# An attention and mixture-of-experts kernel: the gathered rows of an expert block turned by DMA in the mixed loop

## The chip, the cores and the metric

The kernel runs on one core of one Trainium2 chip. The metric is the device time of one execution in microseconds (us); three runs of the kernel before are shown, and their median is what a change is held against. The core's engines are TensorE (PE), VectorE (DVE), ScalarE (ACT) and GpSimd (POOL); SyncE (SP) issues most of the DMAs. Each works through its own stream of instructions in order, and semaphores tie the streams together.

## The reference

The input x has 64 batches of 256 rows of 1024 numbers, the context 64 batches of 256 rows of 256. All are float32. First comes attention with 32 query heads on 8 shared key heads of 32 numbers, the context being both keys and values, and then a mixture of 8 experts of which each row uses two:

```python
x = x + attention(layernorm(x), ctx, ctx)
xf = layernorm(x).reshape(16384, 1024)
top, ids = top_k(xf @ router_w.T, 2)
w = softmax(top)
rows = xf[order // 2]                  # the 32768 (row, expert) pairs, sorted by expert
gate, up = split(ragged_dot(rows, w1.T, counts))     # 2 x 704 columns
y = ragged_dot(silu(gate) * up, w2.T, counts)        # back to 1024
x = x + sum over the two experts of (y * w)
```

## The kernel before, in words

Every matrix product that matters is made of float16 parts: a number is split into a high and a low part, and three products (high by high, high by low, low by high) are summed in PSUM.

The program has three stages. `prepare_weights` splits and turns the experts' weights and stores them. `fuse` is the mixed loop: it runs over the 64 batches in steps and works on several batches at once (the layer norm and turned keys of batch i, the turned queries, maxima and first scores of batch i - 1, the last scores and the sums of batch i - 2, the second layer norm of batch i - 3, the router of batch i - 4), and from step 13 on also on one expert block of 512 gathered rows, block m = i - 13. There are 55 such blocks. `run_experts` computes what rows are left in blocks of 256.

A step is cut into eight parts k = 0 to 7, and each part into eight places; at each place PE does its share of the block's 400 expert products (`piece`), between the attention's instructions. Of the 400, 264 are up products (`up_product`, eleven groups of 24, into `e_y` from the turned rows `xT`, in the trace `e_xt`); they end in part 5. The other 136 are down products (`down_product`, eight groups of 17). Nothing is scheduled by a planner: the order is the order in which each engine's `iteration` is written. Steps 0 to 5 and the last ones are unrolled; the middle runs in loops whose body is two steps, and the loop with experts makes 24 passes (steps 14 to 61).

While block m is in its down products, the rows of block m + 1 are brought in. POOL gathers them from DRAM in four pieces of 128 rows (`gather`, line 1139) into `xg` (`e_xg`), which has room for two pieces; a row is 2048 float16 numbers, the high parts and then the low parts. Each piece must then be turned, so that the 1024 columns lie on partitions: PE transposes 128 by 128 squares, eight squares to a group, into the one PSUM bank `TR` (`turn_rows`, line 796), and DVE copies the group to `xT` (`rows_in`, line 1491). A piece has two groups, a block eight; each stands just ahead of a group of down products (`experts` on PE, `turns` on DVE). `TR` also serves the turned queries (line 744), keys (line 778) and normed rows (line 762), so each turn first waits until the one before it has been copied out. The semaphores are `turned` (PE to DVE and to the next gather) and `x_there` (DVE to PE).

SP's queue in a step loads the down weights (`load_w2`), the eleven up weights in a ring of four (`load_w1`, line 591), the residual (`load_xres`, line 570), the context and x (lines 563 and 558), stores the normed rows and the residual rows (lines 649 and 658), and in each odd part copies two rows of maxima, which DVE has just made, into the queries (`max_rows`, line 577); the scores of that batch wait for them. Steps 12 to 66 turn a block's rows; in steps 12 to 64 of these SP also has maxima rows in part 7.

Two further waits touch this: ACT scales the down products into `rows` (`weigh`, line 1054), whose two buffers come free when POOL's adding scatter (`add_rows`, line 1151) has landed; and the exponents (`exps`, lines 964 and 965) stand behind `weigh` in ACT's stream, while the scores use one PSUM bank, so that a score waits for the exponents of the one before.

Of the kernel before, what the change touches and what calls it, by code (L numbers as in the profile page):

```python
# [5 lines left out]
P = 128  # L6
# [14 lines left out]
LAG = 13  # L21
# [323 lines left out]
def fuse(nc, x, ctx_in, x1, xn_parts, slots, w1_parts, w2_parts, scales, router_parts, router_scale, ident,  # L345
# [29 lines left out]
    with ExitStack() as ctx:  # L375
# [106 lines left out]
        turned, x_there = sem("e_turned"), sem("e_x_there")  # L482
# [58 lines left out]

        def turns(at_):

            return [(f - UPS) // ROW for f in piece(at_) if f >= UPS and (f - UPS) % ROW == 0]
# [6 lines left out]
        def _(sp):  # L551
# [59 lines left out]

            load_x(0)
# [3 lines left out]
            def iteration(i, par, fused):  # L616
                m, m1 = i - LAG, i - LAG + 1
                now, soon = live(m, fused), live(m1, fused)
                for k in range(8):
# [15 lines left out]
                    if soon and k == 5:  # L635
                        load_w1(m1, 1, e1)
                        load_w1(m1, 2, e1)
                    if k == 5 and on(i - 1):
                        load_xres(i - 1, 1 - par)
# [11 lines left out]
                    if k == 6 and on(i + 1):  # L651
                        load_ctx(i + 1, 1 - par)
                    if k == 7 and on(i + 1):
                        load_x(i + 1)
# [6 lines left out]
                    if k % 2 == 1 and on(b):  # L661
                        max_rows(b, p)

# [5 lines left out]
        def _(pe):  # L669
# [56 lines left out]
            def turn_q(i, k, par, fused):  # L726
                b, j = i - 1, k // 2
                if k % 2 == 1 or not on(b):
                    return
                if j == 0:  # L730
                    pe.wait_ge(n["q_low"], b * 2 + 2)
                    pe.wait_ge(n["k_there"], b * 2 + 2)
                    if live(i - LAG, fused):
                        pe.wait_ge(x_there, (i - LAG + 1) * GR)
                elif j == 3 and live(i - LAG + 1, fused):
                    pe.wait_ge(x_there, (i - LAG + 1) * GR + 3)
                elif j < 3 and on(i - 4):
                    pe.wait_ge(n["x2_there"], (i - 4) * 4 + 2 * j)
                else:
                    pe.wait_ge(n["q_there"], b * 4 + j)  # L740
                for hp in range(4):
                    for c in range(2):
                        head = 8 * j + 2 * hp
                        last = pe.transpose(TR[:, 2 * hp + c, :],
                                            qsrc[:, 1 - par, c, head:head + 2, :].rearrange("p a b -> p (a b)"),
                                            ident16[:, :])
                last.then_inc(n["q_turned"], 1)

            def turn_x(i, k, fused):
# [5 lines left out]
                if k in (0, 2) and on(i - 1):  # L755
                    pe.wait_ge(n["q_there"], (i - 1) * 4 + (k // 2 + 1))
                elif k == 0:
                    pe.wait_ge(x_there, (i - LAG + 1) * GR)
                else:
                    pe.wait_ge(n["x2_there"], b * 4 + k)  # L760
# [5 lines left out]
            def turn_k(i, k, fused):  # L766
# [4 lines left out]
                if live(i - LAG + 1, fused):  # L771
                    pe.wait_ge(x_there, (i - LAG + 1) * GR + (4 if tt == 0 else 7))
                elif tt == 1:
# [6 lines left out]

            def turn_rows(i, g):

                m1, c, part = i - LAG + 1, g // 2, g % 2
                pe.wait_ge(xg_in[c % 2], m1 * 32 + 16 * (c // 2 + 1))
                if g == 0 and on(i - 1):
                    pe.wait_ge(n["q_there"], (i - 1) * 4 + 3)
                elif g == 0:
                    pe.wait_ge(n["x2_there"], (i - 4) * 4 + 4)
                elif g == 3 and on(i - 1):
                    pe.wait_ge(n["q_there"], (i - 1) * 4 + 4)  # L790
                elif g in (4, 7) and on(i):
                    pe.wait_ge(n["k_there"], i * 2 + (1 if g == 4 else 2))
                else:
                    pe.wait_ge(x_there, m1 * GR + g)
                for t in range(HT):
                    last = pe.transpose(TR[:, t, :], xg[:, c % 2, part * H + t * P:part * H + (t + 1) * P],
                                        ident16[:, :])
                last.then_inc(turned, 1)
# [58 lines left out]
            def up_product(m, mpar, f):  # L857
# [3 lines left out]
                if r == 0:  # L861
                    if t == 0:
                        pe.wait_ge(x_there, m * GR + GR)
# [40 lines left out]
            def experts(i, at_, par, fused):  # L904
                m = i - LAG
                for f in piece(at_):
                    if f >= UPS and (f - UPS) % ROW == 0 and live(m + 1, fused):
                        turn_rows(i, (f - UPS) // ROW)
# [201 lines left out]
        def _(pool):  # L1110
# [20 lines left out]
            def gather(m1, slot, c):  # L1131
# [5 lines left out]
                at_least(pool, turned, m1 * GR + 2 * (c - 1))  # L1137
# [65 lines left out]
            def iteration(i, par, fused):  # L1203
                m, m1 = i - LAG, i - LAG + 1
                now, soon, before = live(m, fused), live(m1, fused), live(m - 1, fused)
                for k in range(8):
# [12 lines left out]
                    if k == 2 and soon:  # L1219
                        gather(m1, par, 1)  # L1220
                    if k == 6 and now:
# [10 lines left out]
                    if k == 5 and soon:  # L1232
                        gather(m1, par, 2)
# [14 lines left out]
        def _(dve):  # L1248
# [239 lines left out]
            def rows_in(m1, g):  # L1488
                c, part = g // 2, g % 2
                dve.wait_ge(turned, m1 * GR + (g + 1))  # L1490
                dve.tensor_copy(xT[:, part, :, c * P:(c + 1) * P], TR[:, :, :]).then_inc(x_there, 1)

# [37 lines left out]
            def experts(i, at_, par, fused):  # L1530
# [10 lines left out]
                if live(m + 1, fused):  # L1541
                    for g in turns(at_):
                        rows_in(m + 1, g)
# [508 lines left out]
```

## Time and profile before

| | us |
|---|---|
| three runs | 9312.05, 9311.87, 9307.5 |
| median | 9311.87 |
| span of the profiled execution (no other time of it is listed) | 9311.8 |
| weights, 0 to 410 | 410 |
| steps without experts, 410 to 1270 | 860 |
| mixed steps with turns, 1270 to 7980 | 6710 |
| end of the loop and the remaining blocks | 1331.8 |

The page gives, for one execution, the busy time of each engine, a strip of 40 equal slices, the DMA queues and their issues, and the costliest groups of instructions by line of the kernel. The views behind it are asked for a stretch of time: a timeline of one engine's instructions, groups by line, who waited for whom. A row of a timeline names the start in us, the duration, engine, line and operation, the tile written, the tiles read, the shape and how many in a row; in brackets stands how long the engine was idle before it and what it waited for. Products overlap in PE's pipeline, so the step from one start to the next, and not the duration, is what a product takes of the stream.

### The profile page before, as it was taken

Reading aid. Unit: us, or ns where it says so; the run is one execution under the profiler, and the core shown is the slowest. Engines: PE = TensorE matmul, PEld = TensorE weight load, DVE = VectorE, ACT = ScalarE, POOL = GpSimd, SP = SyncE. Lnnn points to the kernel's source line nnn. Section 1 sums busy time; section 2 is a strip of 40 time slices with the busy share of each in tenths; the row PEclk is TensorE's granted clock in tenths of the full one; section 3 lists DMA queues with packets and bytes.
Section 4 is the critical chain, followed back from the end, with each engine's and each line's share of the span. In section 5 each row is a group of like instructions: output and inputs, shape, how many; then the busy total and the mean of one; then the engine's idle time right before and its main releaser. Section 6 shows DMA issues by size and latency. Waiting matters only on the chain. (4 is left out here: it accounts for less than half of the span.)

```text
span 9311.8 us, 218433 instructions
## 1 busy us (share of the span) xinstructions
PE 8502.3 (91%) x75588; PEld 5017.4 (54%) x75588; DVE 6132.6 (66%) x12065; ACT 4563.2 (49%) x7066; POOL 3794.3 (41%) x4974
## 2 busy tenths in 40 slices
PE   4465679999999999999999999999999999899999
PEld 3333345555555555555555555555555555477777
DVE  7889987766777677677777766777776775222222
ACT  3476665555555555555555555555555554111111
POOL 0056654444444444444444444444444444111111
PEclk8666679999999999999999999999999999999999
DMA  9952125444444554444445444444444444466665
GB/s 365 345 192 105 60 96 149 146 144 136 145 140 138 147 148 144 144 137 145 139 142 148 142 145 134 150 136 140 148 146 144 145 132 145 141 239 243 244 243 189
DMA packets 477436, 1504.27 MB, mean 162 GB/s; under 512 B 94856, under 2 KB 115336, under 8 KB 476304
## 3 DMA queue, kind: packets, MB, share of 16 engines
q1 hardware_dynamic: 383280, 1203.45, 37.5%
q0 software_dynamic: 93152, 287.65, 12.6%
q8 instruction: 604, 9.90, 0.5%
q14 instruction: 400, 3.28, 0.1%
HBM read 1103.63 MB, written 407.16 MB: 162 GB/s over the span
## 5 line engine op out<-in xcount | busy, mean ns | idle before, releaser
L872 PE MATMUL e_y<-e_xt,e_w 128*128 128x512 f16 x14520 | 3524.7, 380 | 0.0
L1191 POOL TENSOR_TENSOR a_pl<-a_p,a_ph 128x512 f16<-128x512 f32 x1024 | 1288.0, 1259 | 2647.8 <-ACT a_ph L965 2647.2
L964 ACT ACTIVATE a_p<-a_sc,a_escale 128x512 f32<-128x512 f32 x1882 | 1296.8, 689 | 2080.9 <-PE a_sc L705 2008.4
L872 PEld LDWEIGHTS e_y<-e_xt,e_w 128*128 128x128 f16 x14520 | 1374.7, 98 | 1373.2 <-issue 20.7
L1357 DVE TENSOR_REDUCE a_nmax<-a_mx 128x2 f32<-128x512 f32 x2048 | 1402.5, 686 | 1049.6 <-PE a_mx L722 1038.5
L898 PE MATMUL e_y<-e_w,e_yt 128*128 128x512 f16 x7480 | 1863.7, 379 | 14.8 <-DVE e_yt L1520 14.8
L965 ACT ACTIVATE a_ph<-a_sc,a_escale 128x512 f16<-128x512 f32 x1882 | 1287.6, 684 | 0.0
L722 PE MATMUL a_mx<-a_ks,a_qs 96*128 96x256 f16 x4096 | 844.2, 290 | 247.1 <-DVE a_nmax L1357 245.9
L898 PEld LDWEIGHTS e_y<-e_w,e_yt 128*128 128x128 f16 x7480 | 698.7, 97 | 678.6 <-DVE e_yt L1520 39.9
L705 PE MATMUL a_sc<-a_qs,a_ks 128*128 128x512 f16 x1882 | 742.4, 394 | 99.0 <-ACT a_ph L965 69.1
L1371 DVE COPY a_qs<-a_tr 64x1024 f16<-64x1024 f16 (+1 forms) x1024 | 702.6, 686 | 174.8 <-issue 64.7
L722 PEld LDWEIGHTS a_mx<-a_ks,a_qs 96*128 96x128 f16 x4096 | 395.0, 102 | 741.0 <-DVE a_nmax L1357 327.2
L1883 PE MATMUL h_y<-h_xt,h_w 128*128 128x256 f16 x6600 | 731.4, 273 | 41.8 <-DVE h_prod L1965 40.9
L1378 DVE TENSOR_TENSOR a_pl<-a_p,a_ph 128x512 f16<-128x512 f32 x1024 | 756.3, 739 | 19.2 <-ACT a_ph L965 18.6
L1883 PEld LDWEIGHTS h_y<-h_xt,h_w 128*128 128x128 f16 x6600 | 645.2, 98 | 129.1 <-issue 46.9
L687 PE MATMUL a_pv<-a_v,a_ph 128*128 128x34 f16 x8192 | 682.0, 180 | 1.8 <-DVE a_att L1390 0.5
L691 PE MATMUL a_pv<-a_v,a_pl 128*128 128x34 f16 x8192 | 678.8, 179 | 0.0
L689 PE MATMUL a_pv<-a_v,a_ph 128*128 128x32 f16 x8192 | 678.3, 178 | 0.0
L687 PEld LDWEIGHTS a_pv<-a_v,a_ph 128*128 128x128 f16 x8192 | 648.3, 97 | 37.2 <-issue 11.1
L689 PEld LDWEIGHTS a_pv<-a_v,a_ph 128*128 128x128 f16 x8192 | 639.4, 97 | 5.3
L691 PEld LDWEIGHTS a_pv<-a_v,a_pl 128*128 128x128 f16 x8192 | 636.9, 97 | 0.0
L1164 POOL TENSOR_TENSOR a_xres<-a_att,a_xres 128x128 f32<-128x128 f32 x1024 | 586.0, 652 | 42.7 <-DVE a_att L1390 40.4
(211 smaller groups left out, 11208.5 us busy)
## 6 DMA issues: line engine op xcount, KB each, us to landing
e_w<-w_parts SPq DMA_DIRECT2D x935, 512.0 KB, 3.3
h_w<-w_parts SPq DMA_DIRECT2D x425, 512.0 KB, 6.6
w_parts<-w_parts SPq DMA_DIRECT2D x136, 512.0 KB, 4.8
a_x<-in_x SPq DMA_DIRECT2D x64, 1024.0 KB, 5.0
a_xres<-in_x SPq DMA_DIRECT2D x64, 1024.0 KB, 9.1
out<-a_xres SPq DMA_DIRECT2D x64, 1024.0 KB, 7.6
xn_parts<-a_xhl SPq DMA_DIRECT2D x64, 1024.0 KB, 11.0
xn_parts<-e_xg SPq DMA_DIRECT2D x56, 1024.0 KB, 13.5
```

The lines of the kernel that those rows point to most:

```text
L687: pe.matmul(PV[:, c, g, 0:D + 2], PH[:, kv % 2, g // 2, tt, cols], V1[:, vp, tt, kv, 0:D + 2], start=tt == 0, stop=False)
L689: pe.matmul(PV[:, c, g, 0:D], PH[:, kv % 2, g // 2, tt, cols], V1[:, vp, tt, kv, D + 2:2 * D + 2], start=False, stop=False)
L691: last = pe.matmul(PV[:, c, g, 0:D + 2], PL[:, kv % 2, g // 2, tt, cols], V1[:, vp, tt, kv, 0:D + 2], start=False, stop=tt == 1)
L722: last = pe.matmul(MX[:, q % 2, g2, :], QS[0:96, kv, g * S + half * P:g * S + half * P + P], KS[0:96, mp, kv, :], start=True, stop=True)
L872: last = pe.matmul(Y[:, bank, :], w1r[:, t % RING, h, pw, :], xT[:, px, h, :], start=r == 0, stop=r == 3 * HT - 1)
L898: last = pe.matmul(Y[:, bank, :], yT[:, py, t, c * P:(c + 1) * P], w2b[:, t, pw, half * (H // 2):(half + 1) * (H // 2)], start=r == 0, sto ...
L964: act.activation(PF[:, q, :], src, ACT.Exp, scale=escale[:, sp_:sp_ + 1])
L965: act.activation(PH[:, kv % 2, h, tt, :], src, ACT.Exp, scale=escale[:, sp_:sp_ + 1]).then_inc(n["exps"], 1)
L1191: pool.tensor_tensor(PL[:, kv % 2, q // 2, q % 2, :], PF[:, q, :], PH[:, kv % 2, q // 2, q % 2, :], ALU.subtract).then_inc(n["p_low"], 1)
L1357: dve.reduce_max(nmax[:, half, kv * G + 2 * gp:kv * G + 2 * gp + 2], MX[:, q % 2, :, :], AX.X, negate=True).then_inc(n["maxed"], 1)
L1378: dve.tensor_tensor(PL[:, kv % 2, q // 2, q % 2, :], PF[:, q, :], PH[:, kv % 2, q // 2, q % 2, :], ALU.subtract).then_inc(p_low2, 1)
L1883: last = pe.matmul(y1[:, bank, :], w1b[:, j, t, pw, :], xT[:, px, t, :], start=n == 0, stop=n == 3 * HT - 1)
```

## The change

In the mixed loop the gathered rows are no longer turned by PE and copied by DVE. SP issues a DMA transpose for each of the four pieces, from `xg` in SBUF to `xT` in SBUF: one instruction turns 128 rows of 2048 numbers, all sixteen squares. PE's `turn_rows`, DVE's `rows_in` and the semaphores `turned` and `x_there` go; two semaphores `x_turned`, one for each buffer of `xg`, take their place. The first up product of a block waits for both of them, and the third and fourth gather wait for the first and second transpose.

The diff, cut to its core (waits of the other turns on `x_there`, which go or become the wait that the turn has without experts, are left out):

```diff
-        turned, x_there = sem("e_turned"), sem("e_x_there")
+        x_turned = [sem("e_x_turned0"), sem("e_x_turned1")]
...
+            def turn_rows(m1, c):
+
+                if c == 0:
+                    at_least(sp, y1_there, m1 * FT)
+                sp.wait_ge(xg_in[c % 2], m1 * 32 + 16 * (c // 2 + 1))
+                settle(sp, sp_passed)
+                sp.dma_start_transpose(xT[:, :, :, c * P:(c + 1) * P].rearrange("p a t s -> p (a t) s"),
+                                       xg[:, c % 2, :]).then_inc(x_turned[c % 2], 16)
...
                     if soon and k == 5:
                         load_w1(m1, 1, e1)
                         load_w1(m1, 2, e1)
+                        turn_rows(m1, 0)
+                        turn_rows(m1, 1)
...
                     if k == 6 and on(i + 1):
                         load_ctx(i + 1, 1 - par)
+                    if soon and k == 6:
+                        turn_rows(m1, 2)
                     if k == 7 and on(i + 1):
                         load_x(i + 1)
...
                     if k % 2 == 1 and on(b):
                         max_rows(b, p)
+                    if soon and k == 7:
+                        turn_rows(m1, 3)
...
-            def turn_rows(i, g):
-
-                m1, c, part = i - LAG + 1, g // 2, g % 2
-                pe.wait_ge(xg_in[c % 2], m1 * 32 + 16 * (c // 2 + 1))
...
-                for t in range(HT):
-                    last = pe.transpose(TR[:, t, :], xg[:, c % 2, part * H + t * P:part * H + (t + 1) * P],
-                                        ident16[:, :])
-                last.then_inc(turned, 1)
...
                 if r == 0:
                     if t == 0:
-                        pe.wait_ge(x_there, m * GR + GR)
+                        for s in range(2):
+                            pe.wait_ge(x_turned[s], m * 32 + 32)
...
                 for f in piece(at_):
-                    if f >= UPS and (f - UPS) % ROW == 0 and live(m + 1, fused):
-                        turn_rows(i, (f - UPS) // ROW)
...
-                at_least(pool, turned, m1 * GR + 2 * (c - 1))
+                at_least(pool, x_turned[c % 2], m1 * 32 + 16 * (c // 2))
...
                     low_p(i, k, 1)
                     if k == 2 and soon:
                         gather(m1, par, 1)
+                    if k == 6 and soon:
+                        gather(m1, par, 2)
                     if k == 6 and now:
                         add_rows(m, 1 - par, 0)
...
-                    if k == 5 and soon:
-                        gather(m1, par, 2)
...
-            def rows_in(m1, g):
-                c, part = g // 2, g % 2
-                dve.wait_ge(turned, m1 * GR + (g + 1))
-                dve.tensor_copy(xT[:, part, :, c * P:(c + 1) * P], TR[:, :, :]).then_inc(x_there, 1)
```

How it moves instructions, at three places. SP's queue at the end of the loop's second step, from the context's load in part 6 to the jump back, before:

```order
L563 DMA a_ctx<-in_ctx 128x2x256
L32 REGISTER_ALU
L558 ISA [waits a_q_low]
L558 DMA a_x<-in_x 128x2x1024
L656 REGISTER_ALU
L658 ISA [waits a_x1_done]
L658 DMA out<-a_xres 128x2x1024
L575 REGISTER_ALU
L577 DMA a_qs<-a_mhl 1x8x256 [waits a_max_low]
L577 DMA a_qs<-a_mhl 1x8x256
```

and now (line 554 is the load of x, 667 the store of the rows, 573 the maxima rows):

```order
L614 DMA_TRANSPOSE e_xt<-e_xg 128x16x128 [waits e_xg_in0]
L32 REGISTER_ALU
L554 ISA [waits a_q_low]
L554 DMA a_x<-in_x 128x2x1024
L665 REGISTER_ALU
L667 ISA [waits a_x1_done]
L667 DMA out<-a_xres 128x2x1024
L571 REGISTER_ALU
L573 DMA a_qs<-a_mhl 1x8x256 [waits a_max_low]
L573 DMA a_qs<-a_mhl 1x8x256
L614 DMA_TRANSPOSE e_xt<-e_xg 128x16x128 [waits e_xg_in1]
```

The third transpose stands ahead of the load of x, and the fourth behind the last maxima rows; the first two (not in this piece) stand behind the last of the four up weights of part 5 and ahead of the residual load.

PE's stream at the end of the loop's first step, from the last group of down products to the first up product of the next block, before:

```order
L898 MATMUL e_y<-e_w,e_yt 128x512 x2
L792 REGISTER_ALU [waits e_xg_in1]
L796 MATMUL a_tr<-ident,e_xg 128x128 [waits a_k_there]
L796 MATMUL a_tr<-ident,e_xg 128x128 x7
L887 REGISTER_ALU
L898 MATMUL e_y<-e_w,e_yt 128x512 [waits e_weighed]
...
L744 MATMUL a_tr<-ident,a_qsrc 128x128 [waits e_x_there]
L744 MATMUL a_tr<-ident,a_qsrc 128x128 x7
...
L864 ISA [waits e_x_there]
...
L872 MATMUL e_y<-e_xt,e_w 128x512 [waits e_weighed]
```

and now (line 885 is the down product, 751 the queries' turn, 859 the up product):

```order
L885 MATMUL e_y<-e_w,e_yt 128x512 x2
L874 REGISTER_ALU
L885 MATMUL e_y<-e_w,e_yt 128x512 [waits e_weighed]
...
L751 MATMUL a_tr<-ident,a_qsrc 128x128 [waits a_k_there,a_q_low]
L751 MATMUL a_tr<-ident,a_qsrc 128x128 x7
...
L851 ISA [waits e_x_turned1,e_x_turned0]
...
L859 MATMUL e_y<-e_xt,e_w 128x512 [waits e_weighed]
```

The eight transposes are gone, and the wait ahead of the up product is now for the DMA transposes, behind the queries' turn.

POOL's stream in parts 5 and 6, before:

```order
L1164 TENSOR_TENSOR a_xres<-a_att,a_xres 128x128
...
L1139 DMA e_xg<-xn_parts,e_idx 128x2048 [waits e_turned]
...
L1191 TENSOR_TENSOR a_pl<-a_p,a_ph 128x512 [waits a_exps]
...
L1174 TENSOR_TENSOR a_qsrc<-a_x,a_qsrc 128x32x32 [waits a_q_high]
...
L1191 TENSOR_TENSOR a_pl<-a_p,a_ph 128x512 [waits a_exps]
...
L1151 DMA out<-e_rows,e_idx 16384x1024 [waits e_rows_out0,e_rows_out1]
...
L1139 DMA e_xg<-xn_parts,e_idx 128x2048 [waits e_turned]
```

and now (line 1124 is the gather, 1136 the adding scatter, 1176 the low parts of the exponents):

```order
L1149 TENSOR_TENSOR a_xres<-a_att,a_xres 128x128
...
L1176 TENSOR_TENSOR a_pl<-a_p,a_ph 128x512 [waits a_exps]
...
L1159 TENSOR_TENSOR a_qsrc<-a_x,a_qsrc 128x32x32 [waits a_q_high]
...
L1176 TENSOR_TENSOR a_pl<-a_p,a_ph 128x512 [waits a_exps]
...
L1124 DMA e_xg<-xn_parts,e_idx 128x2048 [waits e_x_turned0]
...
L1136 DMA out<-e_rows,e_idx 16384x1024 [waits e_rows_out0,e_rows_out1]
L1124 DMA e_xg<-xn_parts,e_idx 128x2048 [waits e_x_turned1]
```

The third gather has moved past three pieces of work and stands just ahead of the scatter.

## Rows read from the trace of the kernel before

**Rows 1.** The page's first part: busy time, share of the span, instructions.
```profile
PE 8502.3 (91%) x75588; PEld 5017.4 (54%) x75588; DVE 6132.6 (66%) x12065; ACT 4563.2 (49%) x7066; POOL 3794.3 (41%) x4974
```

**Rows 2.** Busy time by stretch: length, PE, PEld, DVE, ACT, POOL, clock, DMA, GB/s.
```profile
1270.00:7980.00 6710.00, 6549.98 (x58327) 3651.18 (x58328) 4726.19 (x9556) 3662.01 (x5552) 3110.29 (x4053) 0.99 0.48 143
```

**Rows 3.** PE's groups by line: busy us, mean ns, idle before and releasers.
```profile
L796 PE MATMUL a_tr<-ident,e_xg 128*128 128x128 f16 x3520 | 269.9, 220 | 6.1 <-DVE e_xt L1491 4.0 <-DVE a_qs L1371 2.1
```

**Rows 4.** DVE's groups by line, same columns.
```profile
L1491 DVE COPY e_xt<-a_tr 128x1024 f16<-128x1024 f16 x440 | 302.6, 688 | 200.2 <-PE a_tr L796 200.2
```

**Rows 5.** PE's timeline: a group of turns, two step starts.
```profile
4054.29 0.61 PE L796 MATMUL a_tr<-ident,e_xg 128*128 128x128 f16 x8
4054.74 0.38 PE L898 MATMUL e_y<-e_w,e_yt 128*128 128x512 f16 x1
...
4070.92 1.46 PE L872 MATMUL e_y<-e_xt,e_w 128*128 128x512 f16 x6
...
4192.42 0.39 PE L705 MATMUL a_sc<-a_qs,a_ks 128*128 128x512 f16 x1 [0.27 <-issue]
...
4193.21 1.46 PE L872 MATMUL e_y<-e_xt,e_w 128*128 128x512 f16 x6
```

**Rows 6.** PE's timeline: instructions that PE stopped for, 4085 to 4213.
```profile
4087.00 0.39 PE L722 MATMUL a_mx<-a_ks,a_qs 96*128 96x256 f16 x2 [0.28 <-DVE a_nmax L1357]
...
4152.93 0.39 PE L898 MATMUL e_y<-e_w,e_yt 128*128 128x512 f16 x1 [0.29 <-DVE e_yt L1520]
...
4196.55 0.39 PE L705 MATMUL a_sc<-a_qs,a_ks 128*128 128x512 f16 x1 [0.37 <-ACT a_ph L965]
...
4202.06 0.38 PE L805 MATMUL a_mi<-a_cmax,a_ones 128*128 128x1 f32 x2 [0.36 <-DVE a_cmax L1432]
...
4210.13 0.61 PE L722 MATMUL a_mx<-a_ks,a_qs 96*128 96x256 f16 x2 [3.05 <-DVE a_nmax L1357]
```

**Rows 7.** PE's waits, 1300 to 7900: us, times, longest.
```profile
PE a_mx L722 <- DVE a_nmax L1357: 67.5, 63, 3.3
```

**Rows 8.** SP's timeline of DMA issues, one step.
```profile
4065.54 1.38 SPq L577 DMA_DIRECT2D a_qs<-a_mhl  x2
...
4149.27 0.39 SPq L570 DMA_DIRECT2D a_xres<-in_x  x1
...
4156.57 1.38 SPq L577 DMA_DIRECT2D a_qs<-a_mhl  x2
...
4165.59 0.37 SPq L558 DMA_DIRECT2D a_x<-in_x  x1
4171.25 0.40 SPq L658 DMA_DIRECT2D out<-a_xres  x1
4187.26 1.37 SPq L577 DMA_DIRECT2D a_qs<-a_mhl  x2
```

**Rows 9.** POOL's timeline, part 6 of the same step.
```profile
4167.20 1.62 POOL L1151 DMA_INDIRECT out<-e_rows,e_idx  x1 [0.16 <-issue]
4169.12 0.99 POOL L1139 DMA_INDIRECT e_xg<-xn_parts,e_idx  x1 [0.30 <-issue]
```

**Rows 10.** DMA queues (packets, MB, share) and issues (KB each, us to landing).
```profile
q1 hardware_dynamic: 383280, 1203.45, 37.5%
...
e_w<-w_parts SPq DMA_DIRECT2D x935, 512.0 KB, 3.3
...
e_xg<-xn_parts,e_idx POOLq DMA_INDIRECT x220, 5.8
```

**Rows 11.** ACT's timeline at the end of the step.
```profile
4189.44 0.69 ACT L1054 ACTIVATE e_rows<-e_y,e_gate 128x512 f32<-128x512 f32 x1 [3.45 <-DMA out<-e_rows,e_idx]
...
4190.59 0.69 ACT L965 ACTIVATE a_ph<-a_sc,a_escale 128x512 f16<-128x512 f32 x1
```

**Rows 12.** Busy time by stretch, ahead of the second scatter; columns of rows 2.
```profile
4178.00:4185.00 7.00, 7.00 (x48) 3.87 (x47) 2.87 (x7) 3.54 (x7) 4.46 (x5) 1.00 0.01 3
```

**Rows 13.** Line 1151, the adding scatter, 1400 to 7600.
```profile
DMA to landing us min/median/max: 5.9/7.2/11.4
```

More of the change, by code:

```diff
@@ L540, in y2_ends @@
             return [(f - UPS) // ROW for f in piece(at_) if f >= UPS and (f - UPS) % ROW == ROW - 1]
-        def turns(at_):
-            return [(f - UPS) // ROW for f in piece(at_) if f >= UPS and (f - UPS) % ROW == 0]
         def wait_par(eng, sems, b, par, each=16):
@@ L732, in turn_q @@
                     pe.wait_ge(n["k_there"], b * 2 + 2)
[L733 to L736, printed above, removed]
                 elif j < 3 and on(i - 4):
@@ L756, in turn_x @@
                     pe.wait_ge(n["q_there"], (i - 1) * 4 + (k // 2 + 1))
-                elif k == 0:
-                    pe.wait_ge(x_there, (i - LAG + 1) * GR)
-                else:
+                else:
+                    if k == 0:
+                        pe.wait_ge(n["q_there"], 4 * B)
                     pe.wait_ge(n["x2_there"], b * 4 + k)
@@ L770, in turn_k @@
                 pe.wait_ge(n["k_low"], i + 1)
-                if live(i - LAG + 1, fused):
-                    pe.wait_ge(x_there, (i - LAG + 1) * GR + (4 if tt == 0 else 7))
-                elif tt == 1:
+                if tt == 1:
                     pe.wait_ge(n["k_there"], i * 2 + 1)
@@ L779, in turn_k @@
                 last.then_inc(n["k_turned"], 1)
-            def turn_rows(i, g):
-                m1, c, part = i - LAG + 1, g // 2, g % 2
-                pe.wait_ge(xg_in[c % 2], m1 * 32 + 16 * (c // 2 + 1))
[L785 to L794, printed above, removed]
-                for t in range(HT):
-                    last = pe.transpose(TR[:, t, :], xg[:, c % 2, part * H + t * P:part * H + (t + 1) * P],
-                                        ident16[:, :])
-                last.then_inc(turned, 1)
             def sum_ctx(i):
@@ L1540, in experts @@
                             low_of(m, t // 2)
-                if live(m + 1, fused):
-                    for g in turns(at_):
-                        rows_in(m + 1, g)
             def iteration(i, par, fused):
```

## The prediction

> **What bounds the kernel now.** I read the page's first two parts, then busy times by stage, then groups by line, then TensorE's waits, then the timelines of all engines over two steps of the mixed loop. The page has TensorE (PE) busy 91% of the span [rows 1]. The mixed loop lies between 1270 and 7980 us: there PE is busy 6550 of 6710 us, clock 0.99, while VectorE (DVE) is at 4726, ScalarE (ACT) at 3662, GpSimd (POOL) at 3110 and the DMA engines at 0.48 [rows 2]. So in this stage time is PE's stream of instructions, and what leaves that stream is gained unless PE waits for something new. One step lasts 121.7 us, from one issue of the last maxima rows to the next (4065.54 to 4187.26, rows 8).
>
> What is left of PE's idle time sits at the start of a step whose two-step loop body has just jumped back: there PE stops 0.37, 0.36 and 3.05 us for ACT and DVE, while the start of a step without that jump shows one stop of 0.28 [rows 6]. The largest entry of the waits list is the same one, 67.5 us over 63 stops for the maxima [rows 7].
>
> **The change part by part.** *Removed from PE:* 3520 transposes, 440 groups of eight [rows 3]. A group begins at 4054.29 and the next product at 4054.74, so it takes 0.45 us of the stream, though 0.61 is shown as its duration, since the end of the last one overlaps what follows [rows 5]. 440 x 0.45 = 198.0 us. The group also stood idle for 6.1 us before it (one bank shared by all turns, rows 3). Together 204.1 us.
>
> *Removed from DVE:* 440 copies of 688 ns [rows 4], 302.6 us. DVE waits 200.2 us for these very transposes and is busy 70% of the stage, so I count this at nothing: in the part of a step where the copies stand PE's timeline has one stop for DVE, 0.29 us for a product's first operand [rows 6], so nothing there becomes earlier by it.
>
> *Added to SyncE's (SP) queue:* four DMA transposes in each of 55 blocks, 512 KB each. Call T the time from the issue of one to its landing. The first two are issued once the eleven up products are done, where now the residual load is issued (4149.27). GpSimd's third gather moves from the end of a step's sixth eighth to the middle of the seventh, where the first adding scatter stands now (4167.20), and that scatter goes behind it; the fourth gather keeps its place (4169.12) [rows 9]. So the first transpose has 18 us and the second 20 before POOL would wait. Should issuing a transpose hold SP itself, some 6 us fit between the residual load and the maxima rows at 4156.57. The third transpose waits on SP until the third gather has landed, 4167.2 + 5.8 = 4173.0, and holds back the load of x (now 4165.59) by 7 us and the store of the rows (4171.25) by 2; next in that queue are the maxima rows at 4187.26, which DVE releases, so 14 us are free [rows 8]. These moves cost nothing as long as T stays under about 10 us.
>
> The fourth transpose is issued behind those maxima rows, and the first up product of the next block waits for it. The rows' issue ends at 4065.54 + 1.38 = 4066.92 and the first product begins at 4070.92: 4.00 us. In the other body it is 4187.26 + 1.37 = 4188.63 to 4193.21: 4.58 [rows 5, 8]. One turn of 0.45 us stands in between and goes, so 3.55 and 4.13 us are left. This is the place that decides: PE stops for T - 3.55 or T - 4.13 in each step that still has maxima rows, which are 53 of the 55.
>
> *The size of T.* The trace shows no DMA that transposes. From below: the weight loads, 512 KB on the same queue, land in 3.3 us [rows 10]; then nothing shows. From above: the shape 128x16x128 of a transpose means sixteen runs of 256 bytes on each of 128 partitions, 2048 pieces, 128 for each of 16 DMA engines. If each cost what a mean packet of this queue costs, 0.375 x 16 x 9311.8 / 383280 = 0.146 us [rows 10], T is 18.7 us. I take 5.8, what the gather of the same 512 KB into the same tile needs [rows 10]: it also lands row by row beside other traffic, and the x load and the row store now run shortly ahead of the fourth transpose. Both ends stay in the range.
>
> The Trainium skill ("VectorE: DVE Perf Modes", section "The three transpose paths") speaks against the change: 1309 ns for 128x128 by the DMA crossbar and 390 by TensorE; sixteen such tiles would make T 20.9 us, an estimate from that page, and the sum 9927. The row contradicts half of it, since TensorE takes 0.45 / 8 = 0.056 us a tile in this stream; no row shows the other half. The Trainium skill's "Advanced Engine Details and Errata", section "X-Bar Transpose (TRN2)", says instead that transposing DMAs are as fast as plain ones; by that T is the weight load's and the sum 9108.
>
> *What of the stop is new.* With T = 5.8 the stop is 2.25 us where no jump back precedes, and 1.67 where one does. The loop makes 24 passes of two steps and so jumps back 23 times; there PE stops 0.37 + 0.36 + 3.05 = 3.78 us a little later anyway, because DVE and ACT come back late [rows 6]. The turn of the queries, which DVE needs first, stands ahead of the new wait, so DVE's lateness does not move with PE and the 1.67 is swallowed. New are 30 x 2.25 = 67.5 us.
>
> **Sum.** 9311.8 - 204.1 + 67.5 = 9175.2 us. The profiled span is 9311.8; the median of the three runs shown is 9311.87, and nothing is listed around the span, so no correction is made.
>
> **Rivals.**
> *The transfer is slow, and PE waits longer for it than the transposes took.* One place: the first up product, behind the fourth transpose. It decides from 30 (T - 3.55) + 23 (T - 4.13 - 3.78) = 204.1, T = 9.3 us; and from T = 10 on, the second transpose also holds the fourth gather (4149.3 + 2 x 10 against 4169.1). At T = 18.7: 30 x 15.15 + 23 x 10.79 = 702.7, so 9810 us. For it: 2048 small pieces, and a first product with under 4 us of cover. Against it: the plain 512 KB transfers have medians of 3.3 and 5.8 us [rows 10], the adding one 7.2 [rows 13]. The first page named above would put it here.
>
> *The transfer is hidden.* T = 3.3: no stop, 9311.8 - 204.1 = 9108. For it: the weight loads' time on the same queue. Against it: pieces of 256 bytes, and the traffic around it. The second page named above would put it here.
>
> *Another wait takes its place: the adding scatter.* ACT already waits 3.45 us for the second scatter before it can weigh the seventh half row, and the exponents that PE's next scores need end at 4191.28 [rows 11], 1.14 us ahead of those scores at 4192.42 [rows 5]. Two turns (0.90) leave PE's stream between the scores whose exponents release that scatter and these, so 0.24 is left. The DMA engines are 1% busy from 4178 to 4185 [rows 12], just ahead of that scatter; the delayed x load and row store now fall there. If the scatter takes its longest, 11.4 in place of 7.2 us [rows 13], PE stops 3.96 us, in place of the transpose's stop, since both run at once: 30 x 3.96 + 23 x 0.18 = 123, so 9231.
>
> *No net change.* T between 8.9 and 9.6 gives back what was gained; about 9312.
>
> **How the numbers follow.** Forecast (T about 4.5 to 7, 9140 to 9210): 0.43. Hidden (under 9140): 0.19. Scatter, or T of 7 to 8.9 (9210 to 9293): 0.10. No change, within 0.2% or 18.6 us, about what a measurement of this kernel can tell: 0.06. Slow: 0.22. So faster 0.72, same 0.06, slower 0.22. The range goes from 9100, just under the hidden case, to 9420, T = 11.3, which leaves out a little of the fast side and about half of the slow rival.
>
> **What would show it.** Right: the transposes' landing in the list of DMA issues near 5.8 us; no group of 3520 transposes; PE's timeline with a stop of about 2 us before the first up product after the query turn, released by a DMA into the turned rows; the 3-us stop for the maxima after a jump back smaller by about that; the step about 119 to 120 us. Wrong: a landing of 10 us or more and the same stop as long as that; POOL waiting at its third or fourth gather; SP's maxima rows issued late and scores that wait for them; or ACT's scatter wait of 3.45 grown by several us.

## The result and the profile after

The changed kernel takes 9257.3 us (median of four runs, 9251.2 to 9260.7), the kernel before 9311.8; the ratio is 0.9943, 95% interval 0.9929 to 0.9957. So 54 us are gained where the forecast had 137: the direction and the range held, the size did not.

The page's first part, the DMA totals and the mixed loop, which now ends at 7900 (columns as in [rows 1, 2, 10]):

```profile
PE 8353.0 (90%) x72068; PEld 4835.5 (52%) x72068; DVE 5898.9 (64%) x11625; ACT 4554.3 (49%) x7066; POOL 3753.9 (41%) x4974
...
DMA packets 935124, 1620.14 MB, mean 175 GB/s; under 512 B 552456, under 2 KB 572936, under 8 KB 933904
...
q1 hardware_dynamic: 840880, 1318.82, 46.1%
```
```profile
1270.00:7900.00 6630.00, 6370.58 (x54672) 3455.21 (x54670) 4487.66 (x9096) 3646.06 (x5542) 3063.61 (x4048) 0.99 0.61 161
```

PE's busy time fell by 149 us. The DMA engines' share in the loop rose from 0.48 [rows 2] to 0.61; the clock's mean over the loop is 0.99 in both, but it fell behind single stops, as shown below. The DMAs of the page (KB each, median us to landing), and SP's time at the line that issues the transposes:

```profile
e_w<-w_parts SPq DMA_DIRECT2D x935, 512.0 KB, 3.5
...
a_x<-in_x SPq DMA_DIRECT2D x64, 1024.0 KB, 6.2
...
e_xg<-xn_parts,e_idx POOLq DMA_INDIRECT x220, 6.5
e_xt<-e_xg SPq DMA_TRANSPOSE x220, 5.9
out<-e_rows,e_idx POOLq DMA_INDIRECT x220, 8.2
```
```profile
L614 SPq DMA_TRANSPOSE e_xt<-e_xg x220: 1586/3406/7454, 1283.7 to 7932.9; - x110
```

A transpose lands in 5.9 us, as forecast (5.8), but issuing it holds SP for 1.6 to 7.5 us (the line gives ns, min/median/max), where a plain load of 512 KB holds it 0.3 at the median. The gathers went from 5.8 [rows 10] to 6.5.

PE's waits over 1300 to 7900 (us, times, longest):

```profile
PE a_mx L733 <- DVE a_nmax L1342: 93.9, 57, 3.7
PE a_sc L716 <- ACT a_ph L950: 87.9, 69, 2.7
PE e_y L885 <- DVE e_yt L1500: 24.2, 51, 0.5
PE e_y L859 <- DMA e_xt<-e_xg: 14.9, 18, 2.6
```

The wait that the forecast was built on, the first up product for the fourth transpose, is the last of the four; another 12.6 us, 11 times, stand at that line with no releaser shown. In its place stand the scores, which wait for ACT's exponents (29.1 us, 37 times, before), and the maxima grew from 67.5 [rows 7]. One end of a step shows why. SP's issues, POOL's second adding scatter, ACT and PE (start, duration, instruction, idle time before it and what ended that):

```profile
4147.44 4.14 SPq L614 DMA_TRANSPOSE e_xt<-e_xg  x1
4151.96 0.82 SPq L554 DMA_DIRECT2D a_x<-in_x  x1
4153.52 0.39 SPq L667 DMA_DIRECT2D out<-a_xres  x1
4160.52 1.42 SPq L573 DMA_DIRECT2D a_qs<-a_mhl  x2
4162.06 3.10 SPq L614 DMA_TRANSPOSE e_xt<-e_xg  x1
```
```profile
4156.56 1.59 POOL L1136 DMA_INDIRECT out<-e_rows,e_idx  x1 [0.16 <-issue]
```
```profile
4165.11 0.69 ACT L1039 ACTIVATE e_rows<-e_y,e_gate 128x512 f32<-128x512 f32 x1 [5.87 <-DMA out<-e_rows,e_idx]
4165.69 0.68 ACT L949 ACTIVATE a_p<-a_sc,a_escale 128x512 f32<-128x512 f32 x1
```
```profile
4167.01 0.47 PE L716 MATMUL a_sc<-a_qs,a_ks 128*128 128x512 f16 x1 [2.05 <-ACT a_ph L950]
...
4185.54 0.61 PE L733 MATMUL a_mx<-a_ks,a_qs 96*128 96x256 f16 x2 [3.51 <-DVE a_nmax L1342]
```

The third transpose waits for the late third gather and holds SP until 4151.6. The load of x and the row store, 1 MB each, go out behind it, 5 and 3 us ahead of the scatter; before, they went out 17 and 12 us ahead of it [rows 8; that scatter was issued at 4182.9]. The scatter lands at 4165.06, after 8.5 us; before, 6.5. ACT wants its buffer and idles 5.87 us, before 3.45 [rows 11]. The exponents behind that weighing are late, and PE stops 2.05 us. The DMA engines over the eight us of the scatter:

```profile
4156.50:4164.50 8.00, 8.00 (x90) 4.79 (x89) 2.71 (x5) 2.17 (x3) 2.49 (x3) 1.00 1.02 248
```

They are full (the view has 1.02); over the eight us from 4182.9 in the kernel before they had 0.44, and just ahead of that 0.01 [rows 12]. The fourth transpose lands at about 4167.4, hidden behind the stop of the scores. That stop lies ahead of the query turn, so DVE gets its turned queries late too, and the 3-us stop after a jump isn't shortened: 3.51 here, 3.05 [rows 6].

A stop costs more than its own length. The same view over the stretches behind these two stops (the clock stands third from the end):

```profile
4160.00:4164.00 4.00, 4.00 (x36) 2.08 (x33) 1.57 (x4) 0.00 (x0) 0.00 (x0) 1.00 1.09 167
4167.00:4171.00 4.00, 3.99 (x18) 2.24 (x19) 2.03 (x10) 1.80 (x3) 0.89 (x1) 0.57 0.13 25
4185.50:4191.00 5.50, 5.46 (x14) 2.05 (x15) 5.40 (x9) 4.10 (x7) 0.00 (x0) 0.50 0.96 217
```

The granted clock is 1.00 ahead of the first stop, 0.57 behind it and 0.50, half of full speed, behind the second, and six up products begun at 4168.12 take 2.68 us where the next six take 1.46. No wait of the list holds this time.

Averaged over 44 steps of the trace, the second scatter lands in 7.8 us (before 6.4), the four transposes in 6.0, 5.2, 8.4 and 5.0.

### The profile page after: what moved, and what is told of

It reads as the page before. It is cut to its first block and busy times, and to the rows that moved or that the text cites. A ratio compares the mean times of both kernels' runs of the same rounds, so it can differ in the third digit from the quotient of the medians.

```text
span 9258.9 us, 210647 instructions
## 1 busy us (share of the span) xinstructions
PE 8353.0 (90%) x72068; PEld 4835.5 (52%) x72068; DVE 5898.9 (64%) x11625; ACT 4554.3 (49%) x7066; POOL 3753.9 (41%) x4974
## 5 line engine op out<-in xcount | busy, mean ns | idle before, releaser
L859 PE MATMUL e_y<-e_xt,e_w 128*128 128x512 f16 x14520 | 3559.8, 383 | 28.3 <-DMA e_xt<-e_xg 14.9
L885 PE MATMUL e_y<-e_w,e_yt 128*128 128x512 f16 x7480 | 1818.7, 379 | 29.2 <-DVE e_yt L1500 24.2
L1039 ACT ACTIVATE e_rows<-e_y,e_gate 128x512 f32<-128x512 f32 x440 | 303.1, 689 | 620.6 <-DMA out<-e_rows,e_idx 320.9
```

Source lines behind the costliest of these rows:

```text
L859: last = pe.matmul(Y[:, bank, :], w1r[:, t % RING, h, pw, :], xT[:, px, h, :], start=r == 0, stop=r == 3 * HT - 1)
L885: last = pe.matmul(Y[:, bank, :], yT[:, py, t, c * P:(c + 1) * P], w2b[:, t, pw, half * (H // 2):(half + 1) * (H // 2)], start=r == 0, sto ...
```

## The experiments

Theory A: the second adding scatter is slowed by the delayed load of x and row store, and stops PE through ACT. Theory B: PE stops for the fourth transpose, as the forecast had it. Theory C: the removal is worth less than 204 us. All ratios are to runs of the kernel before on the same chip; waits of PE are read over 1300 to 7700 where nothing else is said. The diffs are cut to their core, cuts marked by three dots.

**No transposes.** The four `turn_rows` calls and the waits for them are left out, and the up products read a tile of ones, so the values are not the reference's:

```diff
-last = pe.matmul(Y[:, bank, :], w1r[:, t % RING, h, pw, :], xT[:, px, h, :],
+last = pe.matmul(Y[:, bank, :], w1r[:, t % RING, h, pw, :], ones16[:, :].unsqueeze(1).to_broadcast([P, BLOCK // P, P]),
```


> Leaves out the four DMA transposes of each block; the up products read a constant tile of ones in place of the turned rows, so their values are not the reference's, while their number, shapes and order stay. The third gather stays where the changed kernel has it. This is the bare worth of the removal. If the forecast's 204.1 us is right (theories A and B): 9108, between 9095 and 9125, with TensorE's stop ahead of a step's first scores back to about 0.2 us. If the removal itself is worth less (theory C: something else bounds a step now, or the engines' clock falls): 9150 or more.

Measured 9152.2 us, ratio 0.9833 (0.9817 to 0.9850): 157 us gained, not 204. PE's waits:

```profile
PE a_mx L727 <- DVE a_nmax L1333: 83.7, 63, 3.6
PE a_sc L710 <- ACT a_ph L941: 45.4, 61, 1.3
PE e_y L876 <- DVE e_yt L1491: 24.3, 51, 0.5
PE a_mi L785 <- DVE a_cmax L1408: 18.3, 23, 0.9
```

In the kernel before these four were 67.5, 29.1, 14.8 and 16.9. They grew by 43 us: with less work on PE, the same DVE and ACT work comes late. C holds for that part. Over the whole profiled execution PE's busy time fell by 188.7 us (8502.3 to 8313.6), not 198, and its idle time grew by 27. The changed kernel loses another 105 us on top; between the two profiled executions, 109 us apart, 70 are idle time and 39 busy time (8353.0 against 8313.6) of the same 72068 instructions. The mean granted clock is 0.943 there against 0.949, so the slower products behind stops are the likely reason for the 39; no run sets them apart.

**No wait for the transposes.** The up products read ones and the wait at the first of them goes; the transposes stay:

```diff
-                    if t == 0:
-                        for s in range(2):
-                            pe.wait_ge(x_turned[s], m * 32 + 32)
```


> Keeps all DMA transposes, their places and their traffic; only the up products read a constant tile of ones, so nothing on TensorE waits for a transpose. Theory A (TensorE stops ahead of the next scores, because ScalarE waits longer for the second adding scatter; the fourth transpose lies hidden beside that): the time hardly moves, 9235 to 9257. Theory B, the forecast's deciding place (the first up product waits for the fourth transpose): the stop goes, 9180 to 9195.

Measured 9232.9 us, 0.9916 (0.9900 to 0.9933). Of the 105 us only 24 go, 2 more than A allowed; the scores' wait is 95.6 (87.7 in the changed kernel) and the maxima's 101.7. B falls: the other 81 us come from the transposes being issued at all.

**The third gather early.**

```diff
-                    if k == 6 and soon:
-                        gather(m1, par, 2)
...
+                    if k == 5 and soon:
+                        gather(m1, par, 2)
```


> The third gather goes back to the end of the sixth eighth of a step, where the kernel before had it, so the third transpose and what stands behind it on SyncE's queue (load of x, row store) are issued some 7 to 10 us earlier, ahead of the second adding scatter. Theory A: that scatter lands in about 6.5 us again instead of 7.8, the stop ahead of the scores falls from 1.3-1.9 to some 0.3 us, and of the fourth transpose 0.5 to 0.9 us per step show up in its place: 9205 to 9240. Theory B: no change, 9250 to 9262, since the fourth transpose stays where it is.

Measured 9171.8 us, 0.9850 (0.9834 to 0.9867), 85 us better than the changed kernel and more than A expected. SP's issues, and PE at the same end of a step:

```profile
4103.87 2.57 SPq L614 DMA_TRANSPOSE e_xt<-e_xg  x1
4106.82 0.39 SPq L554 DMA_DIRECT2D a_x<-in_x  x1
4109.95 0.40 SPq L667 DMA_DIRECT2D out<-a_xres  x1
...
4126.07 3.04 SPq L614 DMA_TRANSPOSE e_xt<-e_xg  x1
```
```profile
4129.17 0.39 PE L716 MATMUL a_sc<-a_qs,a_ks 128*128 128x512 f16 x1 [0.19 <-issue]
4132.73 1.47 PE L859 MATMUL e_y<-e_xt,e_w 128*128 128x512 f16 x6 [2.71 <-DMA e_xt<-e_xg]
```

The row store is issued 10.6 us ahead of the scatter (4120.57), the scores don't stop here (33.9 us over the loop, 87.7 in the changed kernel), and now PE does stop for the fourth transpose, at the place that the forecast named. The waits of the loop:

```profile
PE e_y L859 <- DMA e_xt<-e_xg: 77.8, 49, 2.8
PE a_mx L733 <- DVE a_nmax L1342: 42.9, 25, 3.7
PE a_sc L716 <- ACT a_ph L950: 33.9, 37, 1.9
```

Beside the run without transposes: 77.8 for the transpose, 40.8 less for the maxima, 11.5 less for the scores, and 17.7 less at `a_mi`, which also waits for DVE (18.3 there, 0.6 here). This stop stands behind the query turn, so it takes over DVE's lateness; with the small entries the net is 14 us by the waits, 20 by the medians.

**The loads first.** The third gather stays late; only SP's order changes, so that the load of x and the row store go out ahead of the third transpose:

```diff
-                    if soon and k == 6:
-                        turn_rows(m1, 2)
...
+                    if soon and k == 7:
+                        turn_rows(m1, 2)
```


> The changed kernel with the third transpose issued behind the load of x and the row store instead of ahead of them; the third gather stays late. Theory A1 (the second scatter is slow because the x load and the row store, held back by the third transpose, fall beside it): it lands in about 6.5 us again, the stop ahead of the scores goes: 9165 to 9215. Theory A2 (the third transpose's own traffic, or its lateness, makes the scatter slow): no gain or slower, 9250 to 9290, since the third transpose now ends closer to that scatter.

Measured 9187.6 us, 0.9863 (0.9847 to 0.9879), as theory A1 had it. The scatter lands in 6.2 us on average, although the third transpose now takes 9.2 and ends closer to it. So it was the load and the store beside the scatter. PE waits 73.2 us for the fourth transpose and 27.2 at the scores.

**A third place for weighed rows.** The second quarter is weighed into the tile of tanh values, so the fourth need not wait for the second scatter:

```diff
+        def rows_of(c, first, size):
+            if c == 1:
+                return th[:, :, :].rearrange("p a b -> p (a b)")[:, first:first + size]
+            return rows[:, 1 if c == 2 else 0, first:first + size]
```


> The changed kernel with a third place for weighed rows (the second quarter of a block is weighed into the tile of the tanh values, which lies idle then), so ScalarE's weighing of the fourth quarter waits for the first adding scatter and no longer for the second. All DMAs stay in their places. Theory A (the second scatter's landing holds ScalarE, and through it the next scores): the stop ahead of the scores goes though the scatter itself stays slow; the fourth transpose then shows at the first up product with some 70 to 80 us in all, as in the runs with the early third gather and with the loads first: 9160 to 9200. If the scatter isn't what ends the scores' stop: 9245 to 9262.

Measured 9191.2 us, 0.9865 (0.9849 to 0.9881), as theory A had it. (The same edit had been put on record once before, with 9170 to 9225 expected, and gave no time.) The scatter is as slow as in the changed kernel, 8.0 us on average, but nobody waits for it; the scores' stop falls to 20.6 us and 85.0 stand at the first up product. Three edits of one chain, in three places (its cause, its order, its end), give the same time within 20 us.

**The same place in the kernel before and without transposes.** The edit is the one above, in either kernel:

```diff
-                    at_least(act, rows_out[c % 2], m * 32 + 16 * (c // 2))
+                    at_least(act, rows_done(c), m * 32 + 16 * (c // 3) if c in (0, 3) else m * 16)
```

> The kernel before (turns on TensorE) with the third place for weighed rows: what that place is worth without the change. The scatter's wait ended TensorE's stops ahead of the scores there for 29 us in all, so 9280 to 9300 if those go; 9305 to 9315 if VectorE's maxima take their place.

> The kernel without transposes (up products read a constant tile of ones; values not the reference's), with the third place for weighed rows. It tells where the 45 us went that the kernel without transposes missed of the forecast's 204. If in ScalarE's wait for the second scatter, which stays where it was when TensorE's work ahead of it shrinks: 9105 to 9120. If in VectorE's lateness at the start of a step: 9140 to 9155.

Before with the place: 9307.7 us, 0.9995 (0.9986 to 1.0005), no change. That is the second case's range, but not its reason: the scores still wait 33.8 us, and the maxima's wait did not grow, it fell from 67.5 to 55.5. So the scatter didn't end the scores' stops there, as the first case assumed. Without transposes: 9124.2 us, 0.9800 (0.9783 to 0.9816), just above what the first case allowed. So 28 of the missing 47 us go with ACT's wait for the scatter. By which stop of PE they came is less clear: it is the maxima's entry that fell, from 83.7 to 66.8 us, and hardly the scores' (45.4 to 44.5). These two and 24.2 at the down products, for DVE's `e_yt`, are what is left there.

**The fourth transpose early**, ahead of the maxima rows:

```diff
+                    if soon and k == 7:
+                        turn_rows(m1, 3)
                     if k % 2 == 1 and on(b):
                         max_rows(b, p)
-                    if soon and k == 7:
-                        turn_rows(m1, 3)
```


> The fourth transpose is issued ahead of the eighth part's maxima rows on SyncE, some 4 us earlier; nothing else moves. Theory B: the stop at the first up product goes, 9180 to 9200. Theory A: its traffic falls on the second adding scatter, so ScalarE's wait and the stop ahead of the scores stay or grow: 9245 to 9275.

Measured 9531.1 us, 1.0237 (1.0217 to 1.0258): slower than the kernel before. Both missed; A had the direction, not the size. The transpose moved further than expected: it was issued 5.5 us behind the second scatter and is now 2.6 us ahead of it, 8 us earlier and not 4. SP, POOL and ACT at one end of a step:

```profile
4144.03 0.38 SPq L554 DMA_DIRECT2D a_x<-in_x  x1
4144.76 0.40 SPq L667 DMA_DIRECT2D out<-a_xres  x1
4145.28 7.68 SPq L614 DMA_TRANSPOSE e_xt<-e_xg  x1
```
```profile
4147.89 1.59 POOL L1136 DMA_INDIRECT out<-e_rows,e_idx  x1 [0.16 <-issue]
```
```profile
4159.09 0.69 ACT L1039 ACTIVATE e_rows<-e_y,e_gate 128x512 f32<-128x512 f32 x1 [8.52 <-DMA out<-e_rows,e_idx]
```

Load, store, transpose and scatter run at once: here the transpose lands in 14.5 us and the scatter in 11.1. PE's scores wait 355.9 us for ACT over 1300 to 7900.

**The same with the third place.** Both edits together:

```diff
+                        turn_rows(m1, 3)
...
-        rows_out = [sem("e_rows_out0"), sem("e_rows_out1")]
+        rows_out = [sem("e_rows_out0"), sem("e_rows_out1"), sem("e_rows_out2")]
```

> The run with the fourth transpose ahead of the eighth part's maxima rows (9531 us), now with the third place for weighed rows. Theory A (its 274 us are all the second scatter, slowed to some 12.7 us by that transpose, holding ScalarE): the loss goes although scatter and transpose stay as slow, and with no transpose left ahead of the first up product it comes to 9115 to 9150. Rival (the transpose and the scatter hold up something else as well, the maxima rows or SyncE's queue): 9200 or more.

Measured 9419.5 us, 1.0109 (1.0092 to 1.0125): the rival's side, but with other waits than it named. PE's waits:

```profile
PE a_sc L730 <- issue: 172.2, 23, 10.4
PE e_y L873 <- DMA e_xt<-e_xg: 155.9, 40, 8.8
...
PE a_sc L730 <- ACT a_ph L964: 10.1, 11, 1.3
```

The wait for ACT went, as A had it, but the transpose itself lands so late, 18.7 us on average, that the first up product waits, and 172 us are waits for nothing that the profile shows, 23 times: once for each jump of the loop.

**Which partner slows the transpose?** Two runs. One has the order of "the loads first" with the fourth transpose straight behind the third:

```diff
+                    if soon and k == 7:
+                        turn_rows(m1, 2)
+                        turn_rows(m1, 3)
                     b, p = mtu(i, k - 1)
```


> The changed kernel with the load of x and the row store ahead of the third transpose, and the fourth transpose straight behind the third, ahead of the maxima rows. The two loads are over when the second adding scatter starts; the fourth transpose and that scatter still run together. Theory S (transpose and adding scatter slow each other): both land in 12 us or more, TensorE stops ahead of the scores as in the run with the fourth transpose early: 9400 to 9550. Theory L (the loads and the transpose together overfill the DMA engines): both land in under 9 us, the transpose is over before the next block: 9140 to 9200.

The other is the last run, fourth transpose early and third place, with the second scatter moved on GpSimd:

```diff
-                    if k == 7 and now:
-                        add_rows(m, 1 - par, 1)
...
                     if k == 7 and now:
+                        add_rows(m, 1 - par, 1)
                         add_rows(m, 1 - par, 2)
```


> The run with the fourth transpose early and the third place for weighed rows (9420 us), with the second adding scatter moved back to the end of the eighth part, beside the third. Loads and fourth transpose stay together, the scatter is away. Theory S: the fourth transpose lands in 6 to 9 us, nothing waits for it, 9120 to 9180 (with some us more if ScalarE then waits for the moved scatter at the start of the next block). Theory L: it still lands in 12 us or more and the first up product waits: 9350 or more.

The first: 9242.9 us, 0.9922 (0.9905 to 0.9938), between the two theories and nearer to L. No transpose stands at PE any more, but the scores wait 89.5 us (27.2 with the loads first alone):

```profile
PE a_sc L715 <- ACT a_ph L949: 89.5, 93, 5.7
```

The second: 9608.3 us, 1.0319 (1.0301 to 1.0336); its time says little, since ACT waited 618.6 us for the moved scatter before it could write the tanh values. Landings, means of the same 44 steps (us); "loads" stands for the load of x and the row store:

| run | fourth transpose runs beside | it lands in | second scatter |
|---|---|---|---|
| changed kernel | end of the scatter | 5.0 | 7.8 |
| loads first | end of the scatter | 5.1 | 6.2 |
| loads first, fourth early | scatter | 5.9 | 7.4 |
| fourth early, scatter late | the loads | 10.4 | not beside it |
| fourth early | the loads and scatter | 15.6 | 12.7 |
| fourth early, third place | the loads and scatter | 18.7 | 15.6 |

Transpose and scatter alone add 0.8 and 1.2 us to each other, far from S's 12, so theory S falls as the cause of the slow transpose. But the 1.2 us are not harmless: the scatter takes 7.4 us, almost as long as in the changed kernel, and the stop of the scores and 55 us of the time come back with it. The loads double the transpose, and all together triple it. L names the right partner, but the loads alone gave 10.4, not its 12.

**Gathers three and four early, transposes three and four in part 6.**

```diff
+                    if k == 5 and soon:
+                        gather(m1, par, 2)
+                        gather(m1, par, 3)
...
                     if soon and k == 6:
                         turn_rows(m1, 2)
+                        turn_rows(m1, 3)
```


> The changed kernel with the third and the fourth gather at the end of the sixth eighth on GpSimd, and the third and fourth transposes one behind the other on SyncE ahead of the load of x; so no transpose stands ahead of the first up product. Theory A: neither the scatter nor a transpose adds a stop, and the time is that of the kernel without any transpose, 9140 to 9170. Rival (contention moves ahead: two gathers, two transposes, two loads and the first adding scatter within 20 us slow each other, GpSimd waits at the fourth gather for the second transpose and its low parts come late): 9190 or more.

> Both edits: third and fourth gathers and transposes early, and the third place for weighed rows. If the 45 us that the kernel without transposes missed of the forecast's 204 are ScalarE's wait for the second scatter, which no longer moves with TensorE: 9100 to 9130. If they are VectorE's lateness at the start of a step, which this buffer doesn't touch: 9135 to 9165.

Alone: 9185.1 us, 0.9868 (0.9852 to 0.9885), between the two cases. No transpose stands at PE; POOL waits 157 us at its gathers, and PE's waits come to 182 us in all, against 177 without transposes. That explains little of the 33 us between the two medians, the rest stays open. With the third place: 9126.5 us, 0.9803 (0.9787 to 0.9819), the first case, within 3 us of the run that has the same place and does no turning at all. It beats both kernels, by 1.97% and 1.4%.

## Why the prediction was wrong

*What bounds the kernel, and what is removed.* PE's stream bounds the loop, as said. The groups of turns went, but the term 204.1 us was too large: the removal alone gave 157. The step priced what left the stream and took the other stops of PE as fixed; four of them grew by 43 us: the DVE and ACT work that ends them did not get earlier. The forecast saw this for one place, the slack of 0.24 us at the scatter, and used it in a rival only.

*The size of T.* 5.8 taken, 5.9 measured; pieces rose by 457,600 under 512 bytes, 2080 in a transpose against the 2048 counted. By the trace it lies between the weight loads' 3.5 and the gathers' 6.5. The Trainium skill ("VectorE: DVE Perf Modes", section "The three transpose paths") has 1309 ns for a 128x128 tile by the DMA crossbar; sixteen times that was the estimate of 20.9 us. Measured are 5.9 us for sixteen, 0.37 us a tile, so the measurement decides against that estimate; no run here turns one tile alone. The Trainium skill's "Advanced Engine Details and Errata", section "X-Bar Transpose (TRN2)", which has transposing DMAs as fast as plain ones, is nearer, though the plain loads on that queue took 3.5.

*"These moves cost nothing as long as T stays under about 10 us."* This step failed, and it cost most: 9257 us against 9172 with the third gather early and 9188 with the loads first, so 85 and 70 us, where the step had none, and T was 5.9. The forecast followed the delayed load of x and row store to the next entry of SP's queue, 14 us off, and found them in time. It didn't follow them to the DMA engines, where they met the scatter. In the step shown the load of x went out 12.7 us closer to the scatter than before and the store 8.6, where the step had delays of 7 and 2: the transpose also held SP for 4.14 us, and the forecast gave that no time here.

*The new stop.* In the changed kernel 14.9 us at the first up product, not 67.5 and more: another stop covers it. With that stop gone the place was right (77.8 and 73.2 us in two runs), and so was the swallowing after a jump, though it was larger: 38 us forecast (23 times 1.67), 58.5 less wait for DVE measured (40.8 and 17.7), so that some 20 us of the 67.5 were left. That the stop is swallowed depended on its standing behind the query turn; the scores' stop stands ahead of it.

*The rivals.* "Another wait takes its place: the adding scatter" is what happened, with the place, the trigger and the swallowed transposes as described; 9231 was computed for it, 9257 came. It had 0.10, together with a T of 7 to 8.9, and its sign, ACT's scatter wait of 3.45 us grown, is in the trace (5.87 in the step shown). The longest scatter of [rows 13] was not needed, the mean rose only by 1.4 us; but it also held up DVE after the jumps, which the forecast put at 0.18 us a time. The run with the third gather early came to 9172, 3 us from the forecast, but that is luck, two errors that cancel: 47 us too much for the removal, and 48 too much for the stop that is left. For the changed kernel the three misses add up: 137 - 47 + 48 - 85 = 53 us, and 54 were measured.

## What to carry to other kernels

When work moves from an engine to the DMA queues, follow each delayed transfer not only to the next instruction of its queue but to whoever waits for the transfers beside it; one window of DMA share over a waited-for transfer (0.44 before, 1.02 after) tells it. Give a DMA that somebody waits for a quiet stretch, and end the wait by another buffer where one lies idle. And price a removal against all stops of the bounding engine: what releases them need not get earlier. Read the engine's busy time beside its waits, as the products behind a stop can run slower (here 39 of the 109 us between the changed kernel and the run without transposes).

## What the runs showed that was not expected

- Issuing a DMA transpose holds SP's queue, 3.4 us at the median and up to 7.5 in the changed kernel, where the other DMAs of the loop held it 0.3 to 0.7 at the median and 2.3 at the most. What sets that time isn't settled; it was longer with the fourth transpose issued right behind the load and the store (7.68 in the step shown, up to 11.6 in that run).
- The fourth transpose (5.0 us in the changed kernel) and the second scatter (6.4 us in the kernel before) took 13 to 19 when they were issued within 5 us of a load and a store. The load and the store did not suffer: 6.4 and 8.3 us at the median in the slowest of these runs, 6.3 and 8.0 in the changed kernel. Why the transpose suffers most wasn't tried.
- In the run with the fourth transpose early and the third place PE waited for nothing shown, 7.5 us on average after each of the 23 jumps (172.2 us; 9.1 in the kernel before). The maxima rows and the exponents don't end these stops: the last of what the score waits for had come 7 to 12 us earlier each time. In all 23 a packet of 16 KB on q8, an instruction queue of the page, ended 1.7 to 3.8 us before PE went on (1.6 or 1.7 in the kernel before). So a late fetch of PE's own instructions fits; no run tests it, or what made it late.
